# A decoder's opening put in the order of first use: context on both halves of the partitions, each batch's norm ahead of its remainder

## The chip, the cores and the metric

One core of a Trainium2 chip runs the whole program. It has TensorE (PE, matrix products into the banks of PSUM), VectorE (DVE), ScalarE (ACT), GpSimd (POOL) and SyncE (SP, which here only issues transfers). Each engine takes its instructions in program order and waits on semaphores. The metric is the device time of one execution in microseconds; smaller is better.

## The reference, cut to what matters

Two decoder layers over x of 4 batches x 256 rows x 256 features, with a context of 4 x 256 x 64. The change concerns the start of the first layer: the norm of x, the projections to q, k and v, and the similarity of the context, whose 76 largest entries per row (top-k) are wanted.

```python
def _L0_attn_ref(x, Wq, bq, Wk, bk, Wv, bv, Wo, bo):        # 16 heads of 16
    q, k, v = proj(Wq, bq), proj(Wk, bk), proj(Wv, bv)      # x @ W.T + b
    scores = jnp.einsum('bhqd,bhkd->bhqk', q, k) / math.sqrt(D)
    scores = jnp.where(causal[None, None], -jnp.inf, scores)
    probs = jax.nn.softmax(scores + _alibi_bias(S)[None], axis=-1)
    ...
def _L0_xattn_ref(h, adj_raw, Wq, Wk, gamma_raw):           # h is the context
    Q = (h @ Wq.T).reshape(b, n, H, d).transpose(0, 2, 1, 3)
    K = (h @ Wk.T).reshape(b, n, H, d).transpose(0, 2, 1, 3)
    sim = jnp.einsum('bhnd,bhmd->bnm', Q, K) / (jnp.sqrt(jnp.float32(d)) * H)
    k = max(1, int(n * TOP_K_RATIO))                        # 76 of 256
    threshold = jax.lax.top_k(sim, k)[0][:, :, -1:]
    A_learned = jax.nn.sigmoid(sim) * (sim >= threshold)
    ...
x = x + _L0_attn_ref(_layernorm(x), ...)
x = x + _L0_xattn_ref(ctx_512, _layernorm(x), ...)
x = x + _L0_ffn_ref(_layernorm(x), ...)                     # 8 experts, top 1
x = x + _L1_attn_ref(_layernorm(x), ...)                    # linear attention
x = x + _L1_xattn_ref(ctx_512, _layernorm(x), ...)
x = x + _L1_ffn_ref(_layernorm(x), ...)
```

## The kernel before

The kernel is one hand-written program per engine; the order of the code is the order on the engine, and semaphores tie the engines together. All of x stays in SBUF as 8 tiles of 128 rows, two to a batch. A product in full precision is made of three fast ones: each operand is split into a high part (`xh`, `awh`, copies of ACT) and a remainder (`xl` by VectorE, `awl` by POOL), and `product3` adds high x high, high x low and low x high.

The opening runs from the loads to the first attention score. What it does, by engine:

- **SP** (L376 to L389) issues the loads: the transposed context `ctxT` and its two weights `xw`, the four batches of x, the four weights `aw` (q, k, v, output), biases (`small_in`), then expert weights.
- **VectorE** (L717 to L734): for each batch `norm_stats` (two `bn_stats`, two `bn_aggr`, variance plus epsilon), then, one batch later, `normalise` to `xn`, for which it waits on POOL's root. After that `low_part` (xl), and per batch three of the ten maxima and three replacements for the top-k of batch 0 (`topk_parts`), the copy of v out of bank 2 with its bias, and the next batch's `low_part`.
- **POOL** (L488 to L498): constants, four `root` (the variance to the power −1/2), four weight splits `awl`; then the router's small weight, and per head `qm`, q masked to one head.
- **ACT** (L1120 to L1155): eight of sixteen alibi distances, four copies of the context products out of PSUM (`cQ`, `cK`), the high parts of three weights, xh of batch 0, four copies of `sim`; then per batch the next xh and the copies of q and k with bias (`project_out`); after the last, the high part of weight 3 and the other eight distances.
- **TensorE** (L1371 to L1411): ten matmuls on constants, four for the context, the transposes of batch 0 (`transpose_norm`), eight for `sim`, then per batch the transposes of the next one and `project`: q into bank 0, k into bank 1, v into bank 2, 12 matmuls each. Bank 2 is single: v of a batch waits for VectorE's copy of the v before. Then, head by head, scores, softmax and values, while VectorE goes on with the top-k.

Of the kernel before, what the change touches and what calls it, by code (L numbers as in the profile page):

```python
# [29 lines left out]
C = 64  # L30
# [31 lines left out]
def decoder(nc, a, sorted_in, sorted_out, out):  # L62
    ctx = ExitStack()
    with ctx:
# [80 lines left out]
        ctxT = sb("ctxT", [C, B * S])  # L145
        xw = sb("xw", [C, 2, C])
        cQ = sb("cQ", [C, B * S])
        cK = sb("cK", [C, B * S])
# [225 lines left out]
        def _(sp):  # L374
            xv = a["x"].rearrange("b (t p) e -> b p t e", p=P)
            sp.dma_start(ctxT[:], a["ctxT"]).then_inc(ctx_in, 16)  # L376
            sp.dma_start(xw[:], a["xw"]).then_inc(ctx_in, 16)
            for b in range(B):
                sp.dma_start(x[:, TB * b:TB * b + TB, :], xv[b]).then_inc(x_in[b], 16)
            for w in range(4):  # L380
                sp.dma_start(aw[:, w, :, :], a["aw"][w].rearrange("(k p) n -> p k n", p=P)).then_inc(aw_in[w], 16)
            sp.dma_start(bcol[:], a["abcol"]).then_inc(small_in, 16)
# [82 lines left out]
        def _(pool):  # L465
# [204 lines left out]
        def _(dve):  # L670
# [46 lines left out]
            for b in range(B + 1):  # L717
                if b < B:
                    dve.wait_ge(x_in[b], 16)
                    norm_stats(ln, tiles(x, b), b % 2)  # L720
                if b >= 1:
                    dve.wait_ge(rstd_ready, b)
                    normalise(tiles(xn, b - 1), tiles(x, b - 1), (b - 1) % 2).then_inc(xn_ready, TB)

            dve.wait_ge(small_in, 48)
            low_part(0, 0)
            for b in range(B):
                if b + 1 < B:
# [380 lines left out]
        def _(act):  # L1109
# [10 lines left out]
            act.wait_ge(span_ready, 1)  # L1120
            distances(0, 8)
            for i, dst in enumerate((cQ, cQ, cK, cK)):
                act.wait_ge(ctx_qk, i + 1)
                act.activation(dst[:, (i % 2) * 512:(i % 2) * 512 + 512], ps[3 + i][0:C, :], ACT.Copy)\
                    .then_inc(ctx_qk_out, 1)
# [5 lines left out]
            for w in range(3):  # L1131
                weight_high(w)
            act.wait_ge(small_in, 48)
            act.activation(gam[:, 1:2], gam[:, 0:1], ACT.Exp, scale=-1.0).then_inc(gam_step, 1)
# [9 lines left out]
            high_part(0, 0)  # L1144
            for i in range(B):
                act.wait_ge(sim_ready, i + 1)
                act.activation(sim[:, TB * i:TB * i + TB, :], ps[3 + i][:].rearrange("p (t s) -> p t s", t=TB), ACT.Copy,
                               scale=1.0 / 16).then_inc(sim_out, 1)
            for b in range(B):
# [204 lines left out]
        def _(pe):  # L1354
# [48 lines left out]
            for t in range(T):  # L1403
                mm = pe.matmul(ps[3 + t // TB][:, (t % TB) * S:(t % TB + 1) * S], cQ[:, t * P:(t + 1) * P],
                               cK[:, (t // TB) * S:(t // TB + 1) * S], start=True, stop=True)
                if t % TB == TB - 1:
                    mm.then_inc(sim_ready, 1)
            for b in range(B):
                if b + 1 < B:
                    transpose_norm(b + 1, b + 1)  # L1410
# [473 lines left out]
```

## Time and profile before

| | |
|---|---|
| time, median of 3 runs | 707.7 us (706.03 to 709.58) |
| the profiled execution, its time | 708.1 us |
| its span, first to last instruction | 706.0 us |
| TensorE busy | 662.8 us (94%) |
| VectorE, ACT, POOL busy | 47%, 40%, 35% |
| mean granted TensorE clock | 0.982 |

A busy share is a mean over stages that have different limits, and matmuls overlap, so 94% is not TensorE at its peak. The rows further down come from timelines (one engine's instructions in order of time), from tables of busy time in stretches, and from the chain that ended last: the work followed back from the last instruction, at each step to what released it.

### The profile page before, as it was taken

What the parts mean: (1) busy time and instruction counts of PE and PEld (TensorE: products, weight loads), DVE (VectorE), ACT (ScalarE), POOL (GpSimd) and SP (SyncE); (2) the same over time, 40 slices, a digit from 0 to 9 for tenths busy, and PEclk for the clock granted to TensorE, in tenths of its full rate; (3) what the DMA queues carried; (4) which work ended last, traced back from release to release, by engine and by line L of the source; (5) the groups of instructions that cost most, each with busy time, mean ns of one, the idle gap of its engine ahead of it and who ended that gap; (6) DMA issues with size and microseconds to landing.
All of it is one profiled execution on the core that took longest, in us unless ns stands there. A gap on an engine that the chain in (4) does not pass through costs nothing.

```text
span 706.0 us, 10982 instructions
## 1 busy us (share of the span) xinstructions
PE 662.8 (94%) x3894; PEld 562.7 (80%) x3894; DVE 329.2 (47%) x956; ACT 282.9 (40%) x612; POOL 243.9 (35%) x240
## 2 busy tenths in 40 slices
PE   8989999998789999848999999999999999988997
PEld 5978979897555666647898889888888988888997
DVE  5989999986411111172111121212121212389898
ACT  6488777852412222254333333233333334520431
POOL 5067543410220000165357353443444402323311
PEclk9999999998999999988999999999999999999999
DMA  8450000004921111024101010101100005000001
GB/s 273 178 172 2 2 2 1 2 1 162 361 73 31 46 46 45 31 60 157 60 23 38 23 37 23 58 23 37 37 22 0 0 1 162 2 1 1 1 16 46
DMA packets 25050, 39.81 MB, mean 56 GB/s; under 512 B 3184, under 2 KB 17712, under 8 KB 24880
## 3 DMA queue, kind: packets, MB, share of 16 engines
q1 hardware_dynamic: 24240, 37.17, 15.8%
q0 software_dynamic: 768, 2.10, 0.9%
q8 instruction: 25, 0.41, 0.2%
q14 instruction: 17, 0.14, 0.1%
HBM read 33.23 MB, written 6.03 MB: 56 GB/s over the span
## 4 chain that ended last, share of the span: by engine, by line
PE 77%; DVE 12%; ACT 3%; POOL 3%; issue 3%; DMA 1%; SPq 0%; POOLq 0%; DVEq 0%; ACTq 0%
PE banks L1357 12%; PE banks L1359 12%; PE banks L1358 12%; PE banks L1568 6%; PE banks L1670 4%; PE banks L1659 4%; PE banks L1584 4%; PE banks L1452 2%; PE banks L1445 2%; PE banks L1728 2%; PE banks L1660 2%; PE banks L1671 2%; PE banks L1444 2%; PE banks L1465 1%; PE banks L1463 1%
## 5 line engine op out<-in xcount | busy, mean ns | idle before, releaser
L949 DVE TENSOR_TENSOR masked<-banks,decay 128x768 f32<-128x768 f32 x32 | 30.6, 958 | 152.8 <-PE banks L1660 152.8
L603 POOL TENSOR_TENSOR square_sum<-square_sum,squares 128x512 f32<-128x512 f32 x32 | 41.1, 1286 | 130.1 <-ACT squares L1275 130.1
L1357 PE MATMUL banks<-xh,wh 128*128 128x512 f32 x192 | 79.0, 411 | 1.4 <-DVE xl L695 1.4
L1359 PE MATMUL banks<-xh,wl 128*128 128x512 f32 x192 | 75.8, 395 | 0.0
L1358 PE MATMUL banks<-xl,wh 128*128 128x512 f32 x192 | 75.7, 394 | 0.0
L526 POOL TENSOR_TENSOR qm<-qT,headmask 128x256 f32<-128x256 f32 x64 | 39.7, 626 | 51.0 <-PE banks L1445 50.8
L1568 PE MATMUL banks<-gu,xgT 128*128 x120 | 54.2, 595 | 1.8 <-ACT xgT L1209 1.8
L956 DVE SCALAR_TENSOR_TENSOR heads<-gd,banks 128x512 f32 (+1 forms) x32 | 22.0, 687 | 63.6 <-PE banks L1671 63.6
L1275 ACT ACTIVATE squares<-banks 128x512 f32<-128x512 f32 x32 | 19.2, 599 | 64.5 <-DVE heads L956 64.5
L1357 PEld LDWEIGHTS banks<-xh,wh 128*128 128x128 f32 x192 | 36.8, 191 | 8.1 <-DVE xl L695 1.7
L1359 PEld LDWEIGHTS banks<-xh,wl 128*128 128x128 f32 x192 | 36.5, 190 | 8.3
L1568 PEld LDWEIGHTS banks<-gu,xgT 128*128 128x128 f32 x120 | 22.6, 190 | 24.6 <-issue 24.0
L1358 PEld LDWEIGHTS banks<-xl,wh 128*128 128x128 f32 x192 | 36.8, 191 | 6.5
L1357 PE MATMUL banks<-vh,xh 128*128 128x256 f32 x128 | 37.6, 294 | 1.1 <-ACT vd L1269 1.1
L1445 PE MATMUL banks<-kT,qm 128*128 128x256 f32 x128 | 38.2, 380 | 0.0
L1670 PE MATMUL banks<-masked,vd 128*128 128x256 f32 x128 | 38.2, 380 | 0.0
L1659 PE MATMUL banks<-qd,kd 128*128 128x256 f32 x128 | 38.1, 379 | 0.0
L1176 ACT ACTIVATE pr<-pr,nmax 128x128 f32<-128x128 f32 x64 | 25.5, 399 | 29.2 <-DVE nmax L826 29.1
L898 DVE TENSOR_TENSOR rh<-banks,rgate 128x512 f32<-128x512 f32 x15 | 10.4, 692 | 57.2 <-PE banks L1577 33.2
L1359 PE MATMUL banks<-vh,xl 128*128 128x256 f32 x128 | 36.2, 283 | 0.0
L1358 PE MATMUL banks<-vl,xh 128*128 128x256 f32 x128 | 36.2, 283 | 0.0
L1452 PE MATMUL banks<-ident,pr 128*128 128x128 f32 x192 | 32.0, 276 | 3.8 <-ACT prT L1183 3.4
(274 smaller groups left out, 1827.3 us busy)
## 6 DMA issues: line engine op xcount, KB each, us to landing
gu<-in_gu SPq DMA_DIRECT2D x8, 1024.0 KB, 9.9
head_raw<-in_heads SPq DMA_DIRECT2D x16, 384.0 KB, 3.1
dn<-in_dn SPq DMA_DIRECT2D x8, 512.0 KB, 9.5
v_raw<-in_vpairs SPq DMA_DIRECT2D x8, 256.0 KB, 2.6
wo<-in_wo SPq DMA_DIRECT2D x1, 2048.0 KB, 8.8
sorted_in<-zero_row SPq DMA_DIRECT2D x15, 128.0 KB, 3.4
xg<-sorted_in SPq DMA_DIRECT2D x15, 128.0 KB, 2.1
sorted_out<-yb SPq DMA_DIRECT2D x15, 128.0 KB, 1.7
```

Source lines behind the costliest of these rows:

```text
L526: pool.tensor_tensor(qm[:, n % QM, :], qT[:, h // HB, ds(b * S, S)], headmask[:, h % HB:h % HB + 1].broadcast_to([P, S]), ALU.mult)\
L603: pool.tensor_tensor(square_sum[:, half], square_sum[:, half], squares[:, half], ALU.add)\
L949: dve.tensor_tensor(masked[:, p], banks[:, 4:6, 0:S + P], decay[:, ds(h, 1), :].broadcast_to([P, TB, S + P]), ALU.mult).then_inc(masked_re ...
L1357: pe.matmul(dst, lh, rh, start=first, stop=False)
L1358: pe.matmul(dst, lh, rl, start=False, stop=False)
L1359: return pe.matmul(dst, ll, rh, start=False, stop=last)
L1445: pe.matmul(bank[:, P:3 * P], qm[:, n % QM, P:2 * P], kT[:, h // HB, ds(b * S, S)], start=True, stop=True).then_inc(s_ready, 1)
L1452: last = pe.transpose(ps[2 + n % 2][:, i * P:(i + 1) * P], pr[:, n % PR, i * P:(i + 1) * P], ident[:])
L1568: last = pe.matmul(ps[1 + 4 * (j % 2) + bank][:], xgT[:, j % 2, k, :], gu[:, ds(e, 1), k, bank * FI:(bank + 1) * FI], start=(k == 0), stop ...
L1584: last = pe.matmul(ps[4][:, 0:E], rhT[:, j % 2, m, :], dn[:, ds(e, 1), m, :], start=(m == 0), stop=(m == FB - 1))
L1659: pe.matmul(ps[4 + j][:, 0:S], kd[:, i, c0:c0 + P], qd[:, i, c0:c0 + S], start=True, stop=True)
L1670: pe.matmul(ps[6 + p][:, j * S:(j + 1) * S], vd[:, t, i * D1:(i + 1) * D1], masked[:, p, j, 0:S], start=True, stop=False)
```

## The change

Five things, all in the opening:

1. The context, its weights and its products lie on both halves of the partitions: two batches on the first 64, two on the last 64, each half with its own copy of `xw`. That is four loads in place of two; the context matmuls and those for `sim` alternate between the halves.
2. Loads of x and of the weights alternate.
3. VectorE does a batch's norm right behind its statistics, and the remainders of batches 0 and 1 between them.
4. POOL alternates roots and weight splits. TensorE transposes the next batch between the q and the k part of a projection.
5. ACT begins with the context copies; the distances go in four groups of four behind `project_out`.

```diff
-        ctxT = sb("ctxT", [C, B * S])
-        xw = sb("xw", [C, 2, C])
+        ctxT = sb("ctxT", [P, HALF])
+        xw = sb("xw", [P, 2, C])
...
-            sp.dma_start(ctxT[:], a["ctxT"]).then_inc(ctx_in, 16)
-            sp.dma_start(xw[:], a["xw"]).then_inc(ctx_in, 16)
+            for half in range(2):
+                sp.dma_start(ctxT[half * C:(half + 1) * C, :], a["ctxT"][:, half * HALF:(half + 1) * HALF]).then_inc(ctx_in, 16)
+                sp.dma_start(xw[half * C:(half + 1) * C, :, :], a["xw"]).then_inc(ctx_in, 16)
...
+            load_x(0)
+            load_aw(0)
+            load_x(1)
+            load_aw(1)
+            load_aw(2)
+            load_x(2)
+            load_x(3)
+            load_aw(3)
...
-            root(0, 0)
-            root(1, 1)
-            root(2, 0)
-            root(3, 1)
             for w in range(4):
+                root(w, w % 2)
                 pool.wait_ge(awh_ready, w + 1)
...
+            first_stats(0)
+            first_norm(0)
+            first_stats(1)
+            low_part(0, 0)
+            first_norm(1)
+            first_stats(2)
+            first_norm(2)
+            low_part(1, 1)
+            first_stats(3)
+            first_norm(3)
...
-            act.wait_ge(span_ready, 1)
-            distances(0, 8)
...
+            ctx_out(0)
+            ctx_out(1)
+            weight_high(0)
+            ctx_out(2)
+            ctx_out(3)
...
+            high_part(0, 0)
+            weight_high(1)
+            weight_high(2)
+            sim_evac(0, 1)
+            sim_evac(1, 3)
...
                 project_out(b)
+                if b == 0:
+                    sim_evac(2, 4)
+                    sim_evac(3, 4)
+                else:
+                    distances(4 * (b - 1), 4 * b)
             weight_high(3)
-            distances(8, H0)
+            distances(12, H0)
...
-            pe.wait_ge(ctx_in, 32)
+            pe.wait_ge(ctx_in, 64)
             for i in range(4):
-                pe.matmul(ps[3 + i][0:C, :], xw[:, i // 2, :], ctxT[:, (i % 2) * 512:(i % 2) * 512 + 512],
-                          start=True, stop=True).then_inc(ctx_qk, 1)
+                rows = slice((i % 2) * C, (i % 2 + 1) * C)
+                pe.matmul(ps[3 + i][rows, :], xw[rows, i // 2, :], ctxT[rows, :], start=True, stop=True).then_inc(ctx_qk, 1)
...
+                    if w == 0 and b + 1 < B:
+                        transpose_norm(b + 1, b + 1)
```

VectorE from the second batch on, before: statistics (`stats`, `mv`, `ve`), norms (`xn`), then both remainders (`xl`) and the top-k (`top`, `work`).

```order
L685 TENSOR_SCALAR xn<-x,mv,rstd 128x256 x2
L676 BN_STATS stats<-x 128x6 x2
L679 BN_AGGR mv<-stats 128x2 x2
L681 TENSOR_SCALAR ve<-mv 128x2
L685 TENSOR_SCALAR xn<-x,mv,rstd 128x256 x4
L695 TENSOR_TENSOR xl<-banks,xh 128x2x256 x2
L707 MAX top_65<-sim 128x8 x2
```

And now, from the statistics of batch 1:

```order
L690 TENSOR_SCALAR ve<-mv 128x2
L704 TENSOR_TENSOR xl<-banks,xh 128x2x256
L694 TENSOR_SCALAR xn<-x,mv,rstd 128x256 x2
L685 BN_STATS stats<-x 128x6 x2
L688 BN_AGGR mv<-stats 128x2 x2
L690 TENSOR_SCALAR ve<-mv 128x2
L694 TENSOR_SCALAR xn<-x,mv,rstd 128x256 x2
L704 TENSOR_TENSOR xl<-banks,xh 128x2x256
```

The norms of batches 0, 2 and 3 moved directly behind their own `ve`, and the two remainders went in between, ahead of the statistics of later batches.

POOL behind its constants, before:

```order
L484 AFFINE_SELECT mask<-mask 128x256
L490 TENSOR_TENSOR rstd<-ve,mhalf 128x2 x4
L498 TENSOR_TENSOR awl<-aw,awh 128x512 x4
L502 CAST rwh<-rw 128x16
L503 TENSOR_TENSOR rwl<-rw,rwh 128x16
L526 TENSOR_TENSOR qm<-qT,headmask 128x256 x6
```

And now (the pair of rows stands four times):

```order
L496 AFFINE_SELECT mask<-mask 128x256
L502 TENSOR_TENSOR rstd<-ve,mhalf 128x2
L507 TENSOR_TENSOR awl<-aw,awh 128x512
L502 TENSOR_TENSOR rstd<-ve,mhalf 128x2
L507 TENSOR_TENSOR awl<-aw,awh 128x512
```

Each later root moved behind the weight split ahead of it.

ACT at the end of the projections, before (`mask` is the memory of the alibi span):

```order
L1140 ACTIVATE qT<-banks,bcol 128x256 x2
L1140 ACTIVATE kT<-banks,bcol 128x256 x2
L1129 ACTIVATE awh<-aw 128x512
L1118 ACTIVATE alibi<-mask 128x256 x8
L1176 ACTIVATE pr,psums<-pr,nmax 128x128
```

And now:

```order
L1158 ACTIVATE qT<-banks,bcol 128x256 x2
L1158 ACTIVATE kT<-banks,bcol 128x256 x2
L1137 ACTIVATE alibi<-mask 128x256 x4
L1146 ACTIVATE awh<-aw 128x512
L1137 ACTIVATE alibi<-mask 128x256 x4
L1207 ACTIVATE pr,psums<-pr,nmax 128x128
```

Four distances moved ahead of the high part of the fourth weight.

## Rows read from the trace of the kernel before

**Rows 1.** The page, part 4: shares of the chain that ended last, by engine.
```profile
PE 77%; DVE 12%; ACT 3%; POOL 3%; issue 3%; DMA 1%; SPq 0%; POOLq 0%; DVEq 0%; ACTq 0%
```

**Rows 2.** Busy us by stretch: PE, PEld, DVE, ACT, POOL, then granted clock, DMA.
```profile
20.00:24.00 4.00, 4.00 (x36) 4.00 (x35) 3.96 (x14) 1.87 (x5) 0.00 (x0) 1.00 1.03 410
```

**Rows 3.** Timeline, DVE, opening: start, duration, line, operation, [idle before <-releaser].
```profile
5.82 0.75 DVE L676 BATCH_NORM_STATS2 stats<-x 128x6 f32<-128x256 f32 x2 [5.82 <-DMA x<-in_x]
...
8.10 0.73 DVE L685 TENSOR_SCALAR xn<-x,mv,rstd 128x256 f32<-128x256 f32 x2
8.75 0.74 DVE L676 BATCH_NORM_STATS2 stats<-x 128x6 f32<-128x256 f32 x2
...
9.89 0.73 DVE L685 TENSOR_SCALAR xn<-x,mv,rstd 128x256 f32<-128x256 f32 x2
...
11.67 0.73 DVE L685 TENSOR_SCALAR xn<-x,mv,rstd 128x256 f32<-128x256 f32 x2
12.66 1.69 DVE L685 TENSOR_SCALAR xn<-x,mv,rstd 128x256 f32<-128x256 f32 x2 [0.27 <-POOL rstd L490]
14.56 0.69 DVE L695 TENSOR_TENSOR xl<-banks,xh 128x512 fp32r<-128x512 f32 x1 [0.20 <-ACT xh L1112]
17.34 0.69 DVE L695 TENSOR_TENSOR xl<-banks,xh 128x512 fp32r<-128x512 f32 x1 [2.09 <-ACT xh L1112]
17.95 0.74 DVE L707 MAX8 top<-sim 128x8 f32<-128x256 f32 x2
...
34.07 0.68 DVE L733 TENSOR_TENSOR v<-banks,brow 128x512 f32<-128x512 f32 x1
```

**Rows 4.** Timeline, one instruction each, of DVE and POOL, 12.9 to 14.4 us.
```profile
12.99 1.36 DVE L685 TENSOR_SCALAR xn<-x,mv,rstd 128x256 f32<-128x256 f32 x1
12.91 1.29 POOL L498 TENSOR_TENSOR awl<-aw,awh 128x512 fp32r<-128x512 f32 x1 [0.29 <-ACT awh L1129]
```

**Rows 5.** Timeline, POOL, end of the opening.
```profile
35.13 1.30 POOL L498 TENSOR_TENSOR awl<-aw,awh 128x512 fp32r<-128x512 f32 x1 [18.42 <-ACT awh L1129]
...
36.84 3.47 POOL L526 TENSOR_TENSOR qm<-qT,headmask 128x256 f32<-128x256 f32 x6
```

**Rows 6.** Timeline, SP: issues of the first loads.
```profile
1.45 0.57 SPq L377 DMA_DIRECT2D xw<-in_xw  x1
2.08 2.12 SPq L379 DMA_DIRECT2D x<-in_x  x4
```

**Rows 7.** Timeline, ACT, opening.
```profile
11.72 0.59 ACT L1124 ACTIVATE cK<-banks 64x512 f32<-64x512 f32 x1 [0.27 <-PE banks L1376]
12.22 1.66 ACT L1129 ACTIVATE awh<-aw 128x512 fp32r<-128x512 f32 x3
...
13.87 0.58 ACT L1112 ACTIVATE xh<-banks 128x512 fp32r<-128x512 f32 x1
...
33.70 0.84 ACT L1140 ACTIVATE kT<-banks,bcol 128x256 f32<-128x256 f32 x2 [0.59 <-PE banks L1359]
...
34.95 2.56 ACT L1118 ACTIVATE alibi<-mask 128x256 f32<-128x256 f32 x8
```

**Rows 8.** Timeline, PE, opening.
```profile
7.73 3.96 PE L1376 MATMUL banks<-ctxT,xw 64*64 64x512 f32 x8
...
12.37 3.72 PE L1404 MATMUL banks<-cK,cQ 64*128 64x256 f32 x16
...
16.43 0.36 PE L1357 MATMUL banks<-xh,awh 128*128 128x256 f32 x1
...
20.82 0.60 PE L1367 MATMUL banks<-ident,xn 128*128 128x128 f32 x4
...
34.90 0.35 PE L1357 MATMUL banks<-awh,xh 128*128 128x256 f32 x1 [1.24 <-DVE v L733]
...
37.60 0.46 PE L1444 MATMUL banks<-kT,qm 128*128 128x128 f32 x2 [1.03 <-POOL qm L526]
```

**Rows 9.** Busy us by stretch (columns as in rows 2), later in the kernel.
```profile
163.00:165.00 2.00, 0.84 (x6) 0.84 (x5) 1.11 (x2) 0.00 (x0) 0.00 (x0) 0.50 0.00 0
```

More of the change, by code:

```diff
@@ L144, in decoder @@
         at_ctx = cursor[0]
[L145 to L148 removed]
+        ctxT = sb("ctxT", [P, HALF])
+        xw = sb("xw", [P, 2, C])
+        cQ = sb("cQ", [P, HALF])
+        cK = sb("cK", [P, HALF])
         cursor[0] = at_ctx
@@ L375, in _, with load_x, load_aw @@
             xv = a["x"].rearrange("b (t p) e -> b p t e", p=P)
-            sp.dma_start(ctxT[:], a["ctxT"]).then_inc(ctx_in, 16)
-            sp.dma_start(xw[:], a["xw"]).then_inc(ctx_in, 16)
-            for b in range(B):
+            for half in range(2):
+                sp.dma_start(ctxT[half * C:(half + 1) * C, :], a["ctxT"][:, half * HALF:(half + 1) * HALF]).then_inc(ctx_in, 16)
+                sp.dma_start(xw[half * C:(half + 1) * C, :, :], a["xw"]).then_inc(ctx_in, 16)
+            def load_x(b):
                 sp.dma_start(x[:, TB * b:TB * b + TB, :], xv[b]).then_inc(x_in[b], 16)
-            for w in range(4):
+            def load_aw(w):
                 sp.dma_start(aw[:, w, :, :], a["aw"][w].rearrange("(k p) n -> p k n", p=P)).then_inc(aw_in[w], 16)
+            load_x(0)
[6 more added lines that the diff above has]
+            load_aw(3)
             sp.dma_start(bcol[:], a["abcol"]).then_inc(small_in, 16)
@@ L714, in topk_parts, with first_stats, first_norm @@
                     topk_part(*divmod(r, TOPK_PARTS))
[L717 to L723, printed above, removed]
+            def first_stats(b):
+                dve.wait_ge(x_in[b], 16)
+                norm_stats(ln, tiles(x, b), b % 2)
+            def first_norm(b):
+                dve.wait_ge(rstd_ready, b + 1)
+                normalise(tiles(xn, b), tiles(x, b), b % 2).then_inc(xn_ready, TB)
+            first_stats(0)
[8 more added lines that the diff above has]
+            first_norm(3)
             dve.wait_ge(small_in, 48)
-            low_part(0, 0)
             for b in range(B):
-                if b + 1 < B:
+                if 0 < b < B - 1:
                     low_part(b + 1, b + 1)
@@ L1118, in distances, with ctx_out @@
                     act.activation(alibi[:, h, :], span[:], ACT.Copy, scale=SLOPES[h]).then_inc(alibi_ready, 1)
-            act.wait_ge(span_ready, 1)
-            distances(0, 8)
-            for i, dst in enumerate((cQ, cQ, cK, cK)):
+            def ctx_out(i):
+                dst, rows = (cQ, cQ, cK, cK)[i], slice((i % 2) * C, (i % 2 + 1) * C)
                 act.wait_ge(ctx_qk, i + 1)
-                act.activation(dst[:, (i % 2) * 512:(i % 2) * 512 + 512], ps[3 + i][0:C, :], ACT.Copy)\
-                    .then_inc(ctx_qk_out, 1)
+                act.activation(dst[rows, :], ps[3 + i][rows, :], ACT.Copy).then_inc(ctx_qk_out, 1)
             def weight_high(w):
@@ L1129, in weight_high @@
                 act.activation(awh[:, w], aw[:, w], ACT.Copy).then_inc(awh_ready, 1)
[L1131 to L1134, printed above, removed]
+            ctx_out(0)
[3 more added lines that the diff above has]
+            ctx_out(3)
             def project_out(b):
@@ L1142, in project_out, with sim_evac @@
                     last.then_inc(s_out, 1)
-            high_part(0, 0)
-            for i in range(B):
-                act.wait_ge(sim_ready, i + 1)
+            def sim_evac(i, done):
+                act.wait_ge(sim_ready, done)
                 act.activation(sim[:, TB * i:TB * i + TB, :], ps[3 + i][:].rearrange("p (t s) -> p t s", t=TB), ACT.Copy,
                                scale=1.0 / 16).then_inc(sim_out, 1)
+            high_part(0, 0)
[3 more added lines that the diff above has]
+            sim_evac(1, 3)
+            act.wait_ge(small_in, 48)
+            act.activation(gam[:, 1:2], gam[:, 0:1], ACT.Exp, scale=-1.0).then_inc(gam_step, 1)
+            act.wait_ge(span_ready, 1)
             for b in range(B):
@@ L1402, in _ @@
             pe.wait_ge(ctx_qk_out, 4)
[L1403 to L1407, printed above, removed]
+            for pair_no in range(2):
+                for t in range(TB):
+                    for half in range(2):
+                        rows, c0 = slice(half * C, (half + 1) * C), pair_no * S
+                        mm = pe.matmul(ps[3 + pair_no + 2 * half][:, t * S:(t + 1) * S], cQ[rows, c0 + t * P:c0 + (t + 1) * P],
+                                       cK[rows, c0:c0 + S], start=True, stop=True)
+                        if t == TB - 1:
+                            mm.then_inc(sim_ready, 1)
             for b in range(B):
-                if b + 1 < B:
-                    transpose_norm(b + 1, b + 1)
                 project(b)
```

## The prediction

> **What bounds the kernel now.** I read the page first: TensorE carries 77% of the chain that ended last, VectorE 12% [rows 1]. That is a mean over stages, and the change touches only the opening, the stretch up to the first attention score on TensorE at 37.60 us. So I read that stretch engine by engine, VectorE first. In the window from 20 to 24 us it is busy 3.96 of 4.00 us [rows 2]; TensorE is too, but a busy TensorE there counts matmuls that overlap. The order of starts decides. VectorE begins its share of the top-k (three maxima and three replacements per batch) at 17.95 and from there does only that, the copies of v and the remainders xl, back to back, until it writes v of batch 2 at 34.07 [rows 3]. TensorE's v projection of batch 3 uses the same bank and waits for that write. Its scores then wait for POOL's first masked query qm at 36.84, which stands on POOL behind the split awl of the fourth weight at 35.13, which waits for ACT's awh behind the last kT at 33.70 [rows 5, 7, 8]. So the end of the opening is set by one date, **T0: when VectorE begins the top-k** (now 17.95; v of batch 2 follows 34.07 − 17.95 = 16.12 later, with no wait in between), and by the queue ACT to POOL behind it. An earlier first projection on TensorE moves neither by itself.
>
> **What VectorE does before T0.** Work: four statistics at 1.14 (from 8.75 to 9.89), four norms at 0.65 (8.10 to 8.75), two remainders at 0.61 (17.34 to 17.95): 4.56 + 2.60 + 1.22 = 8.4 us [rows 3]. It can't begin before x of batch 0 has landed, at 5.82. The rest of the 17.95 is waits: 2.09 for xh of batch 1, 0.27 for a root, 0.20 for xh of batch 0 [rows 3], and 0.95 inside a norm, of which more below. The change keeps the 8.4 us and rearranges the waits.
>
> **1. The loads.** The context comes in two halves, each with its own copy of xw: four transfers ahead of x where there were two. SP takes 0.63 us for one (1.45 to 2.08) [rows 6], so x of batch 0 is issued 1.26 later and VectorE begins at 5.82 + 1.26 = 7.08. x of batches 1 to 3 goes behind weights, but VectorE comes to them later too; I price that at nothing, covered by VectorE's own waits below. If that cover is gone it is half a microsecond per transfer passed.
>
> **2. Norm right behind statistics.** Before, the statistics of the next batch stood between a batch's statistics and its norm and hid POOL's root. Where nothing hid it, in the last batch, the norm began at 12.66 and not at 11.67, where its neighbour began behind the statistics: 0.99 us [rows 3]. Now batches 0, 2 and 3 wait like that. VectorE: statistics of batch 0 from 7.08 to 8.22, norm at 9.2, statistics of batch 1 at 9.85, done at 11.0. Then it waits for xh of batch 0.
>
> **3. Remainder of batch 0.** ACT's order is two context copies, awh of weight 0, two more copies, then xh. If TensorE runs the four context matmuls one after the other as now, the last copy ends as now, at 11.72 + 0.59 = 12.31, and xh follows at 12.3 to 12.9; VectorE takes it 0.11 later, as it did (13.87 + 0.58 to 14.56): 13.0 [rows 3, 7]. This is the upper end. The lower end is that matmuls on the two halves of the partitions run at once; no row shows two such matmuls (the ones of before all use the lower 64 rows: 3.96 and 3.72 us [rows 8]). If each pass ran beside one of the other half, 3.96 would lose some 1.3 us and 3.72 some 1.5, ACT's copies would then go back to back and end at 11.8, and VectorE would go on at 12.4.
>
> [...]
>
> **4. Norm against weight split.** POOL now alternates root, awl, root, awl. The row that prices this: the second norm instruction of the last batch began 0.08 after an awl had begun and took 1.36 us where a pair of them takes 0.73, ending 0.15 after the awl (12.91 + 1.29 = 14.20; 12.99 + 1.36 = 14.35) [rows 3, 4]. So VectorE's norm stood still while POOL's split ran. Now awl of weight 2 is queued directly behind the root that releases the norm of batch 2, and its awh is long done: both start within 0.1 us of each other, and the split on the same engine needs no handoff. I take the loss, 1.29 + 0.15 less the norm's own first half, 1.1 us. The norm of batch 1 has the same race with awl of weight 1, whose awh (three in 1.66 us) ACT does right behind xh of batch 0 [rows 7], while VectorE does the remainder: about the same loss. The other end for both is nothing, if the norm starts first.
>
> The Trainium skill (page "SBUF — State Buffer", section "Who interferes with whom") has a rule for this pair of engines: whichever starts first holds the shared port for its whole instruction. The 0.08 us above agrees. By it each loss is all or nothing, and with both missed the sum would be the first rival's.
>
> **5. To T0.** Serial matmuls: remainder 13.0, norm of batch 1 held to 15.25, statistics to 16.4, root and norm of batch 2 at 17.4, held, done at 19.0. The remainder of batch 1 needs xh of batch 1: TensorE ends the context scores at 16.0 as now, and now does the q part of batch 0 (12 of the 36 matmuls that took 16.43 to 20.82: 1.5 us) ahead of the transposes (0.6) [rows 8], so xh is done at 18.8: hidden behind the held norm. Remainder to 19.6, statistics to 20.75, root 0.99, norm 0.65: T0 = 22.4. With overlapping matmuls each step is 0.65 earlier: 21.7. I take the middle, 22.05, since no row decides: **T0 moves by +4.1 us.**
>
> **6. ACT's queue behind kT.** Four of the sixteen alibi distances now stand between the last kT and awh of weight 3: 2.56 × 4/8 = 1.28, 1.25 back to back [rows 7]. Behind that awh are queued POOL's awl, the copies of the router weight and the first qm, for which TensorE waits. v of batch 3 hid 0.1 of this at most. **+1.25 us.** The distances moved beside projections cost nothing, covered by ACT's waits for TensorE; if not, 0.32 each.
>
> **Sum.** From the first score on the same instructions follow in the same order, and nothing there is tied to a date but loads that landed long before. +4.1 + 1.25 = 5.35 us on the profiled execution's 708.1 (span 706.0) is 713.45; the median of the runs shown is 0.4 lower, so **713.0 us**, +0.75%. A measurement of this kernel can tell about 0.5%, 3.5 us, from no change: 704.2 to 711.2.
>
> **Rivals.**
> *Norms win the race.* If both norms start ahead of the splits and the half matmuls overlap: remainder 12.4, norm 13.0, statistics to 14.8, norm of batch 2 at 15.8, xh of batch 1 at 16.6, remainder at 16.7, T0 = 20.1. +2.15 + 1.25 = 3.4: 711.1. For it: the starts are 0.1 us apart. Against: POOL's next instruction waits for no one, and serial matmuls alone put T0 at 22.3 through xh of batch 1.
> *The order pays* (the other side). If TensorE's earlier first projection sets the pace and VectorE's waits close up, T0 is only the work: 7.08 + 8.4 = 15.5, 2.45 earlier; plus 1.25, 706.5. It decides if roots come back inside VectorE's own overhead, under some 0.1 us, and xh of both batches is ready when asked for. Against: 0.99 us was measured for one root.
> *TensorE's clock falls.* VectorE now writes v of batch 0 a third of 16.12 us after T0, at 27.4, and TensorE, through with q and k of batch 1 by about 24.4, waits 3 us for the bank; the longest wait of this kind was 1.24 [rows 8]. From 163 to 165 us the granted clock is 0.50, the 1.2 GHz level, after TensorE had been busy in only part of its time [rows 9]. At that level a batch's 4.4 us of projection doubles, and the period of VectorE, 5.8, hides 1.4 of it: up to +3, of which I take 2: 715.
> *Not at all what it says:* the order of each engine does change as written, so this gets no chance of its own.
>
> **Chances.** Forecast with the held norms 0.60, norms winning 0.16, the clock 0.12, the order paying 0.07, and 0.05 for a gain that I don't see. Forecast and clock end above 711.2: slower 0.72. The first rival and the second end inside: same 0.23. Faster 0.05. The range takes in the first rival and the clock, with 0.4 to 0.9 for the spread of the runs shown: 710.2 to 715.4.
>
> **What would show it.** In the profile after: x of batch 0 read at 7.1; VectorE waits of 0.9 to 1.0 for POOL's root ahead of three norms; a norm of some 1.3 us beside an awl; the first top-k maximum at 21.7 to 22.4; the first score on TensorE near 43; v of batch 3 written before the first qm. Context matmuls starting in pairs would show the overlap. The forecast is wrong if the top-k begins before 20, or if TensorE's first score comes before 40 though it does not.

## The result and the profile after

The changed kernel takes 712.6 us (median; 710.86 to 713.33) against 707.57 for the one before on the same chip, a ratio of 1.0057 with a 95% interval of 1.0032 to 1.0082. The profiled execution took 712.72, its span 710.7 (before 706.0). Ratios here and below leave out executions in which the core was disturbed (three of the six of run 6, five of the ten of run 7, at most one of any other run); the dates in the tables are those of each kernel's one profiled execution.

Part 4 of the page answers to [rows 1]:

```profile
PE 75%; DVE 13%; ACT 4%; issue 3%; POOL 3%; DMA 1%; DVEq 0%; POOLq 0%; ACTq 0%
```

Two hundredths moved from TensorE to the engines that feed it. Where, the timeline of VectorE says. It answers to [rows 3], and its columns are start, duration, line, operation, and in brackets the idle time before it and what ended that:

```profile
6.44 0.75 DVE L685 BATCH_NORM_STATS2 stats<-x 128x6 f32<-128x256 f32 x2 [6.44 <-DMA x<-in_x]
...
8.51 0.74 DVE L694 TENSOR_SCALAR xn<-x,mv,rstd 128x256 f32<-128x256 f32 x2 [0.83 <-POOL rstd L502]
...
12.06 0.69 DVE L704 TENSOR_TENSOR xl<-banks,xh 128x512 fp32r<-128x512 f32 x1 [1.68 <-ACT xh L1131]
12.67 1.70 DVE L694 TENSOR_SCALAR xn<-x,mv,rstd 128x256 f32<-128x256 f32 x2
...
16.34 1.68 DVE L694 TENSOR_SCALAR xn<-x,mv,rstd 128x256 f32<-128x256 f32 x2 [0.81 <-POOL rstd L502]
17.94 0.68 DVE L704 TENSOR_TENSOR xl<-banks,xh 128x512 fp32r<-128x512 f32 x1
...
20.57 0.74 DVE L694 TENSOR_SCALAR xn<-x,mv,rstd 128x256 f32<-128x256 f32 x2 [0.81 <-POOL rstd L502]
21.23 0.74 DVE L716 MAX8 top<-sim 128x8 f32<-128x256 f32 x2
```

The top-k begins at 21.23 in place of 17.95, 3.28 later. Read the brackets: before, VectorE waited 0.27, 0.20 and 2.09 in this stretch, 2.56 in all; now 0.83, 1.68, 0.81 and 0.81, that is 4.13, or 1.57 more. The first read of x is 0.62 later. And the norms of two batches take 1.70 and 1.68 where others take 0.73; before it was one, at 1.69: 0.96 more. 1.57 + 0.62 + 0.96 = 3.15 of the 3.28. GpSimd's own rows show what stood beside the two long norms, as in [rows 4]:

```profile
12.63 1.28 POOL L507 TENSOR_TENSOR awl<-aw,awh 128x512 fp32r<-128x512 f32 x1 [0.45 <-ACT awh L1146]
15.61 0.70 POOL L502 TENSOR_TENSOR rstd<-ve,mhalf 128x2 f32<-128x2 f32 x1 [1.70 <-DVE ve L690]
16.27 1.27 POOL L507 TENSOR_TENSOR awl<-aw,awh 128x512 fp32r<-128x512 f32 x1
```

Each split started 0.04 and 0.07 ahead of the norm. Now TensorE's timeline, for [rows 8]:

```profile
7.21 1.93 PE L1408 MATMUL banks<-ctxT,xw 64*64 64x512 f32 x8
...
11.46 2.00 PE L1440 MATMUL banks<-cK,cQ 64*128 64x256 f32 x16 [1.51 <-ACT cK L1142]
13.39 0.39 PE L1388 MATMUL banks<-xh,awh 128*128 128x256 f32 x1
...
26.63 0.36 PE L1388 MATMUL banks<-awh,xh 128*128 128x256 f32 x1 [4.03 <-DVE v L752]
...
38.34 0.35 PE L1388 MATMUL banks<-awh,xh 128*128 128x256 f32 x1 [0.92 <-DVE v L752]
...
42.55 0.46 PE L1478 MATMUL banks<-kT,qm 128*128 128x128 f32 x2 [2.55 <-POOL qm L535]
```

The context's matmuls take half of what they took (1.93 for 3.96, 2.00 for 3.72), and the first projection starts at 13.39 instead of 16.43. What that gained is handed back at 26.63 in one wait of 4.03 for VectorE. The first score comes at 42.55 instead of 37.60: 4.95 later. Of this 3.28 is the start of the top-k, and 1.67 arose between that and the first score (21.32 for 19.65). Two things are seen there. In the table of stretches the granted clock falls behind the long wait (columns as in [rows 2], the clock third from the end):

```profile
24.00:28.00 4.00, 1.37 (x8) 1.40 (x9) 3.96 (x13) 0.69 (x3) 0.00 (x0) 0.88 0.56 225
28.00:32.00 4.00, 4.00 (x27) 4.00 (x27) 3.93 (x16) 0.29 (x1) 0.00 (x0) 0.69 0.00 0
```

And behind the last k, ACT and GpSimd show the queue of [rows 5, 7]:

```profile
37.46 0.84 ACT L1158 ACTIVATE kT<-banks,bcol 128x256 f32<-128x256 f32 x2 [0.59 <-PE banks L1390]
38.19 1.33 ACT L1137 ACTIVATE alibi<-mask 128x256 f32<-128x256 f32 x4
39.42 0.62 ACT L1146 ACTIVATE awh<-aw 128x512 fp32r<-128x512 f32 x1
```
```profile
40.12 1.27 POOL L507 TENSOR_TENSOR awl<-aw,awh 128x512 fp32r<-128x512 f32 x1 [19.58 <-ACT awh L1146]
...
41.79 2.33 POOL L535 TENSOR_TENSOR qm<-qT,headmask 128x256 f32<-128x256 f32 x4
```

The dates of the last kT divide the 1.67. From the start of the top-k to that kT it takes 37.46 − 21.23 = 16.23 for 33.70 − 17.95 = 15.75 before, 0.48 more; from there to the first score 5.09 for 3.90, 1.19 more.

From the first score to the end both profiled executions need the same: 706.0 − 37.6 = 668.4 before, 710.7 − 42.55 = 668.2 after.

### The profile page after: what moved, and what is told of

Same layout as the page of the kernel before. It is cut to its first block, busy times and chain, and to the rows that moved or that the text cites. A ratio compares the mean times of both kernels' runs of the same rounds, so it can differ in the third digit from the quotient of the medians.

```text
span 710.7 us, 10985 instructions
## 1 busy us (share of the span) xinstructions
PE 660.2 (93%) x3894; PEld 562.0 (79%) x3894; DVE 331.0 (47%) x956; ACT 282.1 (40%) x612; POOL 243.7 (34%) x240
## 4 chain that ended last, share of the span: by engine, by line
PE 75%; DVE 13%; ACT 4%; issue 3%; POOL 3%; DMA 1%; DVEq 0%; POOLq 0%; ACTq 0%
PE banks L1388 12%; PE banks L1390 11%; PE banks L1389 11%; PE banks L1602 7%; PE banks L1704 4%; PE banks L1693 4%; PE banks L1618 4%; PE banks L1486 2%; PE banks L1479 2%; PE banks L1762 2%; PE banks L1694 2%; PE banks L1705 2%; DVE xn L694 2%; PE banks L1478 2%; PE banks L1499 1%
## 5 line engine op out<-in xcount | busy, mean ns | idle before, releaser
L1388 PE MATMUL banks<-vh,xh 128*128 128x256 f32 x128 | 37.6, 294 | 1.1 <-ACT vd L1300 1.1
```

The costliest lines, as they stand in the source:

```text
L1388: pe.matmul(dst, lh, rh, start=first, stop=False)
```

## The experiments

All twelve in one table: when VectorE's top-k starts, when the first score starts, the time between, the rest (span less first score), and the ratio to the kernel before.

| kernel | top-k | first score | between | rest | ratio (95%) |
|---|---|---|---|---|---|
| before | 17.95 | 37.60 | 19.65 | 668.4 | 1 |
| after | 21.23 | 42.55 | 21.32 | 668.2 | 1.0057 (1.0032 to 1.0082) |
| 1 weight 3 first | 22.46 | 43.40 | 20.94 | 670.0 | 1.0105 (1.0086 to 1.0124) |
| 2 norms first | 19.97 | 40.88 | 20.91 | 670.7 | 1.0114 (1.0071 to 1.0157) |
| 3 old order, new loads | 23.52 | 44.36 | 20.84 | 666.7 | 1.0165 (1.0117 to 1.0212) |
| 4 context alone | 18.51 | 38.18 | 19.67 | 667.6 | 1.0047 (1.0017 to 1.0077) |
| 5 norms hidden | 15.71 | 35.69 | 19.98 | 668.3 | 0.9994 (0.9974 to 1.0014) |
| 6 clock kept | 21.76 | 42.60 | 20.84 | 669.3 | 1.0117 (1.0070 to 1.0165) |
| 7 = 1 and 2 | 20.41 | 40.47 | 20.06 | 666.8 | 1.0057 (1.0020 to 1.0095) |
| 8 roots twice | 23.80 | 44.91 | 21.11 | 676.9 | 1.0255 (1.0222 to 1.0288) |
| 9 weight 3 early | 18.16 | 37.71 | 19.55 | 666.6 | 0.9978 (0.9960 to 0.9996) |
| 10 x first | 21.00 | 42.30 | 21.30 | 669.2 | 1.0063 (1.0046 to 1.0080) |
| 11 half the constants | 20.10 | 42.09 | 21.99 | 666.7 | 1.0073 (1.0044 to 1.0101) |
| 12 = 5 with 11 | 15.55 | 36.94 | 21.39 | 668.7 | 0.9997 (0.9963 to 1.0030) |

Read it by columns. The first two follow the edits; the rest wanders by two either way (8 apart), and in single steps the ratio does not follow the first score.

**1. Weight 3 ahead of the four distances.** On the changed kernel:

```diff
-                else:
+                elif b < B - 1:
                     distances(4 * (b - 1), 4 * b)
             weight_high(3)
-            distances(12, H0)
+            distances(8, H0)
```

> The changed kernel, with ACT's high part of the fourth weight directly behind the last kT and the last eight alibi distances behind it. The theory (VectorE's date T0 plus ACT's queue ahead of the first masked query): T0 stays at 21.2 us, the weight split on POOL starts 1.25 earlier, at 38.9, and the first score on TensorE at 41.3 instead of 42.55; the time is 1.25 us under the changed kernel's, about 711.4 (+0.5% on before). A rival (the first score waits for v of the last batch or for TensorE itself): first score within 0.2 us of 42.55, same time as the changed kernel.

TensorE's last wait before the first score fell as it should:

```profile
43.40 0.46 PE L1478 MATMUL banks<-kT,qm 128*128 128x128 f32 x2 [1.34 <-POOL qm L535]
```

From v of batch 3 to the first score it is now 43.40 − 42.10 = 1.30, in the changed kernel 42.55 − 40.04 = 2.51: the four distances cost 1.21. From the last kT (39.51) it is 3.89, which is the 3.90 of before the change. But the first score is later. In this execution TensorE's matmuls got short later in the opening: the context's took 2.65, the longest of the eight 1112 ns and the shortest 589, where in the changed kernel they took 1.93 with a longest of 640. The column of granted clock reads 1.00 from 3 us on in both, so that this is the clock's rise is read from the durations alone. xh of batch 0 came 1.24 later and the top-k with it, and the fall behind the wait held the clock at 0.50 from 28 to 32 us. The total was not lower, so this run alone decides nothing on it.

**2. The norm ahead of the split.** GpSimd waits for a batch's norm before the split that follows its root:

```diff
                 root(w, w % 2)
+                pool.wait_ge(xn_ready, TB * (w + 1))
                 pool.wait_ge(awh_ready, w + 1)
```

> The changed kernel, with POOL waiting for a batch's norm before the weight split that stands behind that batch's root, so that no split runs beside a norm. The theory that each of the two norms stands still for a split: both norms take 0.73 us in place of 1.70 and 1.68, the remainder of batch 1 then waits a little for xh, T0 comes at 19.7 instead of 21.2, the first score 1.5 us earlier, near 41.0, and the time is some 1.5 us under the changed kernel's. A rival (the norms are long for a reason of their own, or the splits that now come later hold up TensorE): T0 within 0.3 us of 21.2, or earlier without a gain at the first score.

```profile
13.08 0.73 DVE L695 TENSOR_SCALAR xn<-x,mv,rstd 128x256 f32<-128x256 f32 x2
16.02 0.73 DVE L695 TENSOR_SCALAR xn<-x,mv,rstd 128x256 f32<-128x256 f32 x2 [0.81 <-POOL rstd L502]
```

Both norms take 0.73; the holding was the split, and it cost 0.97 and 0.95. Of these 1.92 the top-k kept 1.26: xh of batch 0 was 0.41 late in this run, and a split now ran beside the `ve` of batch 2, which took 0.43 instead of 0.17. The first score came 1.67 earlier, for TensorE's wait for v of batch 0 was 2.20 instead of 4.03 and the granted clock stayed at 1.00 from 24 to 40 us. The total kept nothing of it: the rest was 2.5 longer. One piece is visible right behind, where TensorE stood before the first score and then ran at 0.70 from 40 to 44 us.

**3. The old order of VectorE and GpSimd, with the new loads.**

```diff
-            first_stats(0)
-            first_norm(0)
-            first_stats(1)
-            low_part(0, 0)
...
+            for b in range(B + 1):
+                if b < B:
+                    first_stats(b)
+                if b >= 1:
+                    first_norm(b - 1)
+            low_part(0, 0)
+            low_part(1, 1)
```

> The changed kernel, with VectorE and POOL in the order of before (each norm one batch behind its statistics, remainders of batches 0 and 1 last; four roots, then four splits); loads, context halves, ACT and TensorE as changed. The theory: the three exposed roots go and one of the two held norms stays; the remainder of batch 1 then waits for xh behind the q part of batch 0; T0 near 19.0 in place of 21.2, first score near 40.3, time some 2.2 us under the changed kernel's and still 2.5 to 3 over before. A rival (VectorE's order is not what delays the top-k, it is the later loads): T0 within 0.5 us of 21.2.

```profile
9.21 0.75 DVE L686 BATCH_NORM_STATS2 stats<-x 128x6 f32<-128x256 f32 x2 [1.68 <-DMA x<-in_x]
...
15.28 2.61 DVE L695 TENSOR_SCALAR xn<-x,mv,rstd 128x256 f32<-128x256 f32 x2 [0.27 <-POOL rstd L502]
22.91 0.69 DVE L705 TENSOR_TENSOR xl<-banks,xh 128x512 fp32r<-128x512 f32 x1 [4.42 <-ACT xh L1129]
```

I had expected 19.0 and got 23.52. The parts belong together: with weight 0 loaded ahead of x of batch 1, statistics one batch ahead wait 1.68 for the load; and with the transposes behind the q part, xh of batch 1 comes 4.42 after it is wanted, since the q part itself waits for a remainder that now stands behind all norms.

**4. The context on both halves, alone, in the kernel before.**

```diff
-                pe.matmul(ps[3 + i][0:C, :], xw[:, i // 2, :], ctxT[:, ...
+                rows = slice((i % 2) * C, (i % 2 + 1) * C)
+                pe.matmul(ps[3 + i][rows, :], xw[rows, i // 2, :], ctxT[rows, :], ...
```

> The kernel before, with only the context on both halves of the partitions (four loads, paired matmuls, copies to both halves). The theory: the context part costs 0.6 us at the first load and gives it back in shorter matmuls; the remainder of batch 1 comes at about 16.9 and T0 at 17.5 (before: 17.95), first score near 37.2, time within 1 us of before. A rival (the two extra loads ahead of x are the main cost): T0 0.6 to 1.3 later than 17.95 and the time 0.6 to 1.3 over before.

The matmuls are as short as in the changed kernel (2.10 and 2.00), and nothing gains: top-k 0.56 later, first score 0.58, so that the rival is the nearer. x was read at 6.40, 0.58 after [rows 3], and with the context's matmuls this short VectorE's chain in the old order starts at x: its last norm began 0.59 later (13.25). The ratio rose by 0.47%, more than 0.58 us are; where that arose no run shows. Two splits instead of one held its last norm (2.62 for 1.69), and ACT waited 0.61 for gamma ahead of xh.

**5. The roots hidden, the norms first, weight 3 early.** On kernel 4: GpSimd splits behind the last norm, remainder 0 ahead of the last norm, weight 3's high part behind the first q and k.

```diff
+            pool.wait_ge(xn_ready, TB * B)
             for w in range(4):
                 pool.wait_ge(awh_ready, w + 1)
...
+                if b == B:
+                    low_part(0, 0)
                 if b >= 1:
                     dve.wait_ge(rstd_ready, b)
...
                 project_out(b)
+                if b == 0:
+                    weight_high(3)
```

> The order of before (all four batches of x ahead of the weights, statistics one batch ahead so that the roots are hidden) with the context on both halves, the remainder of batch 0 ahead of the last norm, GpSimd's weight splits behind the last norm, and weight 3's high part on ScalarE right after the first batch's q and k. Theory 'the opening sets the end': no norm is held (four of 0.73), the last ends at 14.4, transposes of batch 1 at 13.7, its remainder at about 15.2, top-k starts at 15.8 (before 17.95); q part on TensorE at 15.7 (before 16.43); qm is ready long before the last v part, so the first score follows it without the 1.03 of before: 35.2 if TensorE's own work bounds it, 34.4 if VectorE's top-k does (before 37.60). Total about 2.4 under before: 704.7. Rival 'the rest takes it back': the first score comes at 35 and the total is within 1 of before, because the attention stretch behind it grows by as much (as it did by 1.5 in the run with the norms first).

```profile
12.18 0.73 DVE L687 TENSOR_SCALAR xn<-x,mv,rstd 128x256 f32<-128x256 f32 x2
12.83 0.68 DVE L697 TENSOR_TENSOR xl<-banks,xh 128x512 fp32r<-128x512 f32 x1
13.43 0.72 DVE L687 TENSOR_SCALAR xn<-x,mv,rstd 128x256 f32<-128x256 f32 x2
15.10 0.69 DVE L697 TENSOR_TENSOR xl<-banks,xh 128x512 fp32r<-128x512 f32 x1 [0.95 <-ACT xh L1116]
15.71 0.74 DVE L709 MAX8 top<-sim 128x8 f32<-128x256 f32 x2
```

One wait of 0.95 is left, no norm is held, and the top-k starts 2.24 before the kernel before and 5.52 before the changed one. The first score is 1.91 earlier than before, and the profiled span 2.0 shorter. The ratio, 0.9994, says no difference, and its interval leaves out the 2.4 us (0.34%) that I had expected: what the opening gives is a quarter of a per cent, and the spread of the rest is as large. By the two ratios it is 0.6% under the changed kernel.

**6. The clock kept up.** The changed kernel with 31 matmuls of no use ahead of TensorE's wait for v of batch 0:

```diff
                 pe.wait_ge(aw_split, 3)
+                if b == 1:
+                    pe.wait_ge(sim_out, B)
+                    for i in range(31):
+                        pe.matmul(ps[5][:, 0:S], awh[:, 0, 0, 0:P], xh[:, 0, cols], start=True, stop=True)
                 wait_past(pe, v_out, b)
```

> The changed kernel with 31 matmuls of no use (128 x 256, into a free bank) put on TensorE where it waits 4.03 us for v of batch 0, ahead of that wait. Theory 'the clock's fall costs little here': the granted clock stays 1.00 from 20 to 36 (0.88 and 0.69 in two windows without them), the v part of batch 1 takes 2.9 instead of 4.4, and the first score comes 0.5 earlier, at 42.05; total within 1 of the changed kernel, about 712. Rival 'the clock's fall is the loss': the first score comes at 41 or earlier and the total falls by 1.5 or more, to 711 or less.

```profile
24.00:28.00 4.00, 3.77 (x31) 3.57 (x31) 3.96 (x15) 1.23 (x5) 0.00 (x0) 1.00 0.53 217
28.00:32.00 4.00, 4.00 (x35) 3.88 (x33) 3.93 (x17) 1.31 (x3) 0.00 (x0) 1.00 0.00 0
```

The clock stayed at 1.00, and from the top-k to the first score it took 20.84 instead of 21.32: the fall costs 0.48. The first score itself didn't move (42.60), since the top-k started 0.53 later in this execution. What is left over the 19.65 of before is 1.19, the four distances of run 1 again; up to the last kT it takes 15.76, as before. The total was not lower; its interval overlaps that of the changed kernel and decides nothing.

**7. Runs 1 and 2 together.**

> The changed kernel with both edits that earlier runs made singly: GpSimd waits for a batch's norm before the weight split that follows its root, and weight 3's high part stands right behind the last k. Theory 'the parts add up': top-k starts at 20.0 (21.23 in the changed kernel, 19.97 with the norms first alone), weight 3 gives 1.2 back, the first score comes at 39.7 (42.55), and the total is 2.9 under the changed kernel, about 709.7. Rival 'the rest takes it back': the first score is at 39.7, but the total is no lower than 711.5, as in the two single edits, whose first scores came earlier or were relieved and whose totals did not fall.

Top-k at 20.41 (xh of batch 0 came 0.86 late), then 20.06 to the first score, 1.26 less than in the changed kernel: 40.47. Both edits hold their size side by side. The profiled span, 707.3, is 3.4 under the changed kernel's, yet the ratio is the same. Its interval reaches 0.4% to either side, as much as the 2.9 us in question, so it refutes neither theory; by the profiled execution the parts add up.

**8. Roots computed twice**, in the changed kernel's helper:

```diff
                 pool.wait_ge(var_ready, n + 1)
+                step(pool.tensor_tensor(rstd[:, slot], ve[:, slot], mhalf[:], ALU.pow))
                 pool.tensor_tensor(rstd[:, slot], ve[:, slot], mhalf[:], ALU.pow).then_inc(rstd_ready, 1)
```

> The changed kernel with each of the four opening roots computed twice, one after the other (0.70 more of GpSimd for each). Theory 'the opening hangs on the wait for xh': VectorE waits 1.68 for xh of batch 0 in any case, so the roots of batches 0 and 1 lie in front of that wait and cost 0 and 0.3, and those of batches 2 and 3 cost 0.7 each: top-k starts 1.7 later, at 22.9 (21.23), first score at 44.2, total about 1.7 over the changed kernel. Rival 'every exposed root is on the path', as the prediction had it for three of them: 2.1 or more later, top-k at 23.4 or behind. Third: nothing, if something other than the roots sets these norms: top-k at 21.3.

```profile
9.09 0.74 DVE L695 TENSOR_SCALAR xn<-x,mv,rstd 128x256 f32<-128x256 f32 x2 [1.60 <-POOL rstd L503]
12.80 0.69 DVE L705 TENSOR_TENSOR xl<-banks,xh 128x512 fp32r<-128x512 f32 x1 [1.82 <-ACT xh L1132]
13.72 1.68 DVE L695 TENSOR_SCALAR xn<-x,mv,rstd 128x256 f32<-128x256 f32 x2 [0.23 <-POOL rstd L503]
18.15 1.67 DVE L695 TENSOR_SCALAR xn<-x,mv,rstd 128x256 f32<-128x256 f32 x2 [1.59 <-POOL rstd L503]
...
23.15 0.74 DVE L695 TENSOR_SCALAR xn<-x,mv,rstd 128x256 f32<-128x256 f32 x2 [1.59 <-POOL rstd L503]
```

The top-k came 2.57 later, at 23.80, which taken alone falls to the rival (23.4 or behind). But 0.74 of it is xh of batch 0 (the context's matmuls began 0.51 later and took 2.15), 0.23 the root of batch 1, and 0.78 each the roots of batches 2 and 3. The 0.77 added to the root of batch 0 was lost in the wait for xh. The total rose by far more than the 1.7 that I expected, and the fault is in the edit: twelve later norms use the same helper, so their roots were doubled too, and late in the kernel TensorE's waits grew with them (4.13 instead of 2.58 ahead of one projection). Its total says nothing on the opening.

**9. Weight 3 early, alone, in the kernel before.**

```diff
                 project_out(b)
-            weight_high(3)
+                if b == 0:
+                    weight_high(3)
```

> The kernel before with weight 3's high part on ScalarE moved from behind the last k to behind the first batch's q and k, so that its low part and the first masked q's are done on GpSimd long before they are wanted. Theory 'TensorE's 1.03 ahead of the first score is the wait for qm': first score at 36.6 (37.60), total 1.0 under before. Rival 'there is a floor under that gap', since the run with weight 3 early and the norms first still had 0.94 there with nothing to wait for: first score at 37.5, total as before.

```profile
36.81 0.69 DVE L733 TENSOR_TENSOR v<-banks,brow 128x512 f32<-128x512 f32 x1 [1.84 <-PE banks L1360]
...
37.71 0.46 PE L1445 MATMUL banks<-kT,qm 128*128 128x128 f32 x2 [0.94 <-issue]
```

The rival held. With qm ready long before, TensorE still stood 0.94 of the 1.03 in [rows 8], and the first score was no earlier (from the top-k, 0.10). The profile names no releaser, but TensorE's program has `pe.wait_ge(v_out, B)` ahead of the scores: the copy of v of batch 3 ended at 36.81 + 0.69 = 37.50, 0.21 before the score, and in runs 5 and 12 it was 0.21 and 0.22. So the floor is most likely VectorE's last copy of v; no run moved it. The ratio is nevertheless 0.9978. In the profiled execution the whole gain lies at the other end. Before, from 640 to 650 us, and this kernel in the same stretch:

```profile
640.00:650.00 10.00, 7.42 (x50) 7.24 (x50) 9.32 (x20) 0.00 (x0) 1.03 (x2) 0.83 0.01 2
```
```profile
640.00:650.00 10.00, 7.42 (x63) 7.25 (x62) 9.11 (x20) 0.00 (x0) 1.04 (x2) 1.00 0.01 2
```

TensorE is busy for the same 7.42 with a gap at the start, but once the clock falls behind it and once not, and the stretch from a load issued at 587 to the first output took 681.62 − 586.96 = 94.66 and 679.91 − 586.75 = 93.16: one such fall is worth 1.5 us. Why it came in one and not in the other is open.

**10. x of batch 0 loaded first**, in the changed kernel, ahead of the context's four loads.

> The changed kernel with the load of batch 0 of x ahead of the four loads of the context instead of behind them. Theory 'the chain starts at the context': x is read at about 5 (6.44), the context's matmuls come about 0.6 later (one issue of 0.59), xh of batch 0 with them, and top-k starts at 21.8 (21.23): the earlier x is lost in the wait for xh, and the total is 0 to 0.6 over the changed kernel. Rival 'the chain starts at x', as the prediction's first step had it: top-k starts about 1.3 earlier, at 19.9, and the total falls by as much.

```profile
3.83 0.75 DVE L685 BATCH_NORM_STATS2 stats<-x 128x6 f32<-128x256 f32 x2 [3.83 <-DMA x<-in_x]
...
11.84 0.69 DVE L704 TENSOR_TENSOR xl<-banks,xh 128x512 fp32r<-128x512 f32 x1 [3.09 <-ACT xh L1131]
```

x was read 2.61 earlier and the wait for xh grew; the top-k moved by 0.23, by which the context's matmuls, too, began earlier (6.98 for 7.21). In the changed order this earlier x counts for nothing: the chain starts at the context. That the context was not later either, where I had expected 0.6, led to the next run.

**11. Half the matmuls on constants.** In the changed kernel these run from 3.18 to 7.2, and the context's stand right behind them.

```diff
-        WARM = 10
+        WARM = 5
```

> The changed kernel with 5 matmuls ahead of the context's instead of 10 (in the changed kernel they run from 3.18 to 7.2, and the context's stand right behind). Theory 'the wait for xh starts at these matmuls': the context's loads are there by about 6 (last issue at 2.71 and a median of 2.3 to landing give 5.6 at the earliest, counted from the issue's end), so the context's matmuls start at about 5.8, 1.4 earlier; if the clock rises in time, xh of batch 0 and the start of top-k come 1.0 to 1.4 earlier (top-k at 20.0), and the first score with them, at 41.4; total about 711. Rival 'they are what raises the clock': with half of them the clock rises later, the context's matmuls run at the lower level (2.65 or more against 1.93), and top-k starts no earlier than 20.9; total as the changed kernel's.

```profile
5.70 2.32 PE L1408 MATMUL banks<-ctxT,xw 64*64 64x512 f32 x8
```

The context started at 5.70, 1.51 earlier, and the top-k at 20.10, 1.13 earlier. So it is these matmuls, not a load, that the chain of the changed kernel starts from, and the rival (2.65 or more for the context's, top-k no earlier than 20.9) is refuted. But the first score gained only 0.46:

```profile
24.00:28.00 4.00, 2.49 (x12) 2.52 (x12) 3.96 (x13) 0.00 (x0) 0.00 (x0) 0.50 0.60 240
```

After the same wait of 4.03 for v, TensorE worked at 0.50, the 1.2 GHz level, and the stretch to the first score grew by 0.67. The total was not lower.

**12. The same in kernel 5.**

> The same halving in the kernel with the norms first and weight 3 early, whose VectorE doesn't wait for xh of batch 0. Theory: only its wait of 0.95 for xh of batch 1 can go; top-k starts 0 to 0.6 earlier (15.1 to 15.7), first score 35.2 to 35.7, total within 0.5 of that kernel's 706.5. Rival: the clock rises later, the q part of batch 0 (15.64) runs partly at the lower level, and the first score comes after 36.

The rival held: the clock was 0.88 and 0.69 from 12 to 20 us, VectorE then waited 1.26 for the v part of batch 0, and the first score came at 36.94. No gain on kernel 5.

## Why the prediction was right, and where it was not

The main line held: the opening is set by the start of VectorE's top-k and by the queue from ACT to GpSimd, and both got later. First score +4.95 for a forecast of +5.35; time 712.6 for 713.0, above the 711.2 up to which the prediction would have called it no change. By step:

- **1, the loads.** Forecast 1.26, measured 0.62: x landed 3.09 after its issue at 3.35, before 3.74 after 2.08; the step counted issues only and took the landing as fixed. Run 10 shows that the size didn't matter in the changed order: an x that is 2.61 earlier is lost in the wait for xh.
- **2, exposed roots.** Three as said, with waits of 0.83, 0.81 and 0.81 for the 0.99 forecast. The size was read as a difference of starts, which holds a little more than the wait; read so, the three are 0.9. The working had batch 0's end in the wait for xh, and run 8 shows it there.
- **3, the remainder of batch 0.** Forecast 12.4 to 13.0, measured 12.06. The matmuls on the two halves overlap nearly wholly: 3.72 became 2.00, where the lower bound had taken off 1.5, and 3.96 became 1.93, where it had taken off 1.3 (a part of this is that the first of them were slower before: the longest took 952 ns, 640 after). The Trainium skill (page "TensorE: Matmul & The Clock Gate", section "Part 3: Packing small matmuls — row/col tiling") says that such matmuls run at once; the trace agrees, 2.00 for 3.72. Not seen at all was that the matmuls on constants set where the context begins, at 7.73 in [rows 8]; run 11, with more loads ahead, has it begin at 5.70.
- **4, norm against split.** Forecast 1.1 twice (the dates of step 5 carry 1.0), measured 0.97 and 0.95; run 2 removes both. The Trainium skill (page "SBUF — State Buffer", section "Who interferes with whom") has the one that issues first keep the shared port for its whole instruction; the trace agrees, with splits that began 0.04 and 0.07 ahead and norms that ended 0.46 and 0.48 after them. The first rival, norms winning that race, is refuted by the same rows. That the race can go the other way is seen in run 9, in the order of before: its last norm began at 12.63, the split only at 13.13, and the norm took 0.73 instead of 1.69. The top-k gained nothing by it, since VectorE then waited 1.41 instead of 0.20 for xh of batch 0.
- **5, start of the top-k.** The step that missed most: +4.1 forecast, +3.28 measured. 0.35 of the miss is the middle taken between serial and overlapping matmuls, since the lower end (21.7) was the true one; 0.34 is the earlier xh of step 3; the rest is 0.1.
- **6, four distances.** Forecast 1.25; measured 1.21 in run 1, 1.19 left in run 6.
- **TensorE's clock** was a rival with a chance of 0.12 and a price of 2. It happened, and beside the forecast rather than instead of it: the wait was 4.03 (forecast 3), the clock 0.88 and 0.69 (0.50 assumed throughout), the cost 0.48 by run 6. VectorE's period hid the rest. The dates in it were off: v of batch 0 is written 4.57 after the start of the top-k, before as after, and not a third of 16.12, and TensorE was through at 22.60, not 24.4. That the clock would fall in this wait was right, the price taken four times too high.
- **The order pays** is refuted: TensorE's q part 3.04 us earlier bought one wait of 4.03.

So 4.95 = 3.28 + 1.19 + 0.48; run 1 removes the second term and run 6 the third. The forecast had 4.1 + 1.25 + 0, so it missed by −0.82, −0.06 and +0.48, which cancel in part: that the total came within 0.4 is partly luck.

The sentence that does not hold is the one under the sum, by which the stretch behind the first score stays as it is. It moved by −1.8 to +2.3 (run 8 aside) between kernels whose code there is the same, and what moved it, to about a microsecond, is TensorE's clock. From the first score to 10 us before the end the granted clock was at 0.50 for 20 us in the four traces with the shortest rest (runs 3, 7, 9 and 11: 666.6 to 666.8), for 24 before and after and in runs 4, 5, 6 and 12 (667.6 to 669.3), for 27 in runs 1 and 10 (670.0 and 669.2) and for 31 in run 2 (670.7), which is where its 1.67 went. That after and before agreed to 0.2 was luck too. Whether the date of the first score brings a fall or chance does was not settled: executions of one kernel differ as well, those of run 12 from 704.09 us at a mean granted clock of 0.985 to 713.28 at 0.971.

## What to carry to other kernels

Before moving work to where it is first used, find which engine's start date sets the end, and look at what the old order hid: here statistics of the next batch hid a root of 0.7, and weight splits stood behind all norms, where only the last could be held. An engine that starts earlier but waits for the same partner hands all of it back, and may lose its clock in the wait. Judge single steps of an opening by their dates in the trace: a step of 1 to 2 us is below what totals tell when later clock falls of 1.5 come and go.

## What was not expected of the hardware

- The ten matmuls on constants took from 3.88 to 4.64 us between profiled executions, depending on when they got short (from 421 to 275 ns each, in the longest of these stretches not at all), and the context's eight in the changed order from 1.93 to 2.65; xh of batch 0, and with it the start of the top-k of the changed order, moved by up to 1.24 through that alone. The order of before feels it too: in run 9 the context's matmuls took 4.17 instead of 3.96, and the top-k began 0.21 later, though x was read 0.03 earlier.
- The same holding of a norm by a split stands late in the kernel before, over a far longer split. VectorE and GpSimd:

```profile
636.00 4.90 DVE L685 TENSOR_SCALAR xn<-x,mv,rstd 128x256 f32<-128x256 f32 x2 [0.22 <-POOL rstd L490]
```
```profile
635.94 4.82 POOL L649 TENSOR_TENSOR fbl<-fb,fbh 128x1024 fp32r<-128x1024 f32 x2
```

A norm of 0.73 takes 4.90, the sum of heads behind it is late, and TensorE waits 2.58 for that sum, up to 645.45, ahead of the fall of the clock. Moving that split behind the norm was not tried; it is where the next gain should be looked for.
